# Order of the mixed heads in a vision transformer, fewer filler matmuls, and expert gates spread over 128 partitions

### What is the reference?

```python
for i in range(DEPTH):                       # 4 layers, x: 64 images x 17 tokens x 64
    h = _ln(x, attn_ln_g[i], attn_ln_b[i])
    q, k, v = ...                            # 4 heads of 64
    a = softmax(einsum('bhqd,bhkd->bhqk', q, k) * scale)
    x = x + (a @ v, heads joined) @ Wo[i] + bo[i]
    h = _ln(x, ff_ln_g[i], ff_ln_b[i])
    x = x + gelu(h @ W1[i] + b1[i]) @ W2[i] + b2[i]
...
weights = top-2 of softmax(flat @ router_w.T), normalised      # 9280 tokens x 8
for e in range(8):
    hh = silu(flat @ w1[e].T) * (flat @ w3[e].T)               # 170 hidden
    out = out + weights[:, e:e + 1] * (hh @ w2[e].T)
```

### What was edited?

In the vision phase TensorE's order becomes mix 00, mix 01, mix 10, attend 0, mix 11, turn back 0, attend 1, turn back 1 (half, then quarter). VectorE copies quarter 10 and ScalarE the other three; ScalarE loads the table of the square root between the wide copy of half 0 and the copies of quarter 11. Fillers ahead of some products go. In the expert phase the gated input of odd experts lies on partitions 0 to 63 and that of even ones on 64 to 127, so GpSimd multiplies 128 partitions of 464 elements at a time; weights, gates and their loads are laid out for it, with one load of gate rows more in each block.

```diff
         def project(f, i):
             for q in F2:
-                if not q:
-                    fill(pe, m, 4 * f + 1, 3)
+                if not (q or f):
+                    fill(pe, m, 1, 3)
...
         def scores(f, i):
-            fill(pe, m, 2 if f else 5, 3)
             if f:
+                fill(pe, m, 2, 3)
                 pe.wait_ge(dve_s.sem, dve_s.at("t1", i))
...
         def mix(f, q, i):
             if q:
-                pe.wait_ge(act_s.sem, act_s.at(f"u{f}0", i))
+                mixed_copied(f, 0, i)
             else:
-                fill(pe, m, 4 * f + 2, 5)
+                if not f:
+                    fill(pe, m, 2, 5)
...
         def mlp1(f, i):
-            fill(pe, m, 4 * f + 1, 2)
+            if not f:
+                fill(pe, m, 1, 2)
...
         def mlp2(f, i):
-            fill(pe, m, 1 if f else 5, 2)
+            if f:
+                fill(pe, m, 1, 2)
...
         for i in range(DEPTH):              # TensorE
...
-            for q in F2:
-                for f in F2:
-                    mix(f, q, i)
-            for f in F2:
-                attend(f, i)
-            for f in F2:
-                turn_back(f, i)
+            mix(0, 0, i)
+            mix(0, 1, i)
+            mix(1, 0, i)
+            attend(0, i)
+            mix(1, 1, i)
+            turn_back(0, i)
+            attend(1, i)
+            turn_back(1, i)
...
             exponential(1, i)               # ScalarE
-            for q in F2:
-                for f in F2:
-                    copy_mixed(f, q, i)
-            for f in F2:
-                copy_wide(f, i)
+            copy_mixed(0, 0, i)
+            copy_mixed(0, 1, i)
+            copy_wide(0, i)
+            act.preload_act_table(ACT.Sqrt)
+            copy_mixed(1, 1, i)
+            copy_wide(1, i)
             deviation_mlp(0, i)
...
+        def copy_mixed(i):                  # VectorE, after probabilities(1, i)
+            dve.wait_ge(pe_s.sem, pe_s.at("mixed10", i))
+            for k, p in heads:
+                rows = slice(C * k, C * k + C)
+                u = dve.tensor_scalar(*mixed_rows(1, 0, k, p), W.ag[rows, i:i + 1], W.ab[rows, i:i + 1], ALU.mult, ALU.add)
+            u.then_inc(S.mark("u10"), 1)
...
+    def linear(e):                          # experts
+        return slice(0, C) if e % 2 else slice(C, 2 * C)
...
+            for odd in range(2):
+                one = rows.rearrange("(o j two e) p -> o two j (e p)", o=1, e=NE // 2, two=2)[:, odd]
+                sp.dma_start(gate_rows[s][linear(odd)].rearrange("c j e p -> c j (e p)"), one.broadcast_to([C, JG, NE // 2 * TM])).then_inc(gl[s].sem, 16)
...
-                w, x = wup[:, e, :], gz[s][C:2 * C, e, :]
+                w, gated_rows, plain_rows = wup[:, e, :], linear(e), linear(e + 1)
+                x = gz[s][gated_rows, e // 2, :]
...
-            pe.matmul(ps[0:k, b, 0:N], w[0:C], z[s][0:C], start=True, stop=True)
-            pe.matmul(ps[0:k, b + 1, 0:N], w[C:2 * C], x, start=True, stop=True).then_inc(pe_u.mark(f"up{n}"), 1)
+            pe.matmul(ps[0:k, b, 0:N], w[plain_rows], z[s][plain_rows], start=True, stop=True)
+            pe.matmul(ps[0:k, b + 1, 0:N], w[gated_rows], x, start=True, stop=True).then_inc(pe_u.mark(f"up{n}"), 1)
...
-                pool.tensor_tensor(gz[s][low, 2 * k:2 * k + 2].rearrange("c e (j p) -> c e j p", j=JG),
-                                   z[s][low].rearrange("c (j p) -> c j p", j=JG).unsqueeze(1).broadcast_to([C, 2, JG, TM]),
-                                   gate_rows[s][low, :, 2 * k:2 * k + 2].rearrange("c j e p -> c e j p"), ALU.mult).then_inc(pool_g.mark(f"g{s}{k}"), 1)
+                pool.tensor_tensor(gz[s][:, k].rearrange("c (j p) -> c j p", j=JG), z[s][:].rearrange("c (j p) -> c j p", j=JG),
+                                   gate_rows[s][:, :, k], ALU.mult).then_inc(pool_g.mark(f"g{s}{k}"), 1)
```

More of the change, by code:

```diff
@@ L346 @@
     KT = HID - KF
-    LOADS = 8
+    LOADS = 10
     def __init__(self, nc, stack, landed, dram):
@@ L360, in load @@
         for k, w in enumerate(("ffn_w1", "ffn_w3")):
-            sp.dma_start(self.w13[:, :, k], dram[w][:, 0:KF].rearrange("e k c -> k e c")).then_inc(landed, 16)
+            for odd in range(2):
+                sp.dma_start(self.w13[:, odd::2, (k + odd) % 2], dram[w][odd::2, 0:KF].rearrange("e k c -> k e c")).then_inc(landed, 16)
             sp.dma_start(self.w13_tail[:, :, k], dram[w][:, KF:HID].rearrange("e k c -> k e c")).then_inc(landed, 16)
@@ L679, in vit_phase @@
     X4 = [m.vit_x[:, G * f:G * (f + 1)] for f in F2]
-    fq = [f"{f}{q}" for q in F2 for f in F2]
     both = lambda *names: [f"{n}{f}" for n in names for f in F2]
-    pe_s = Steps(nc, m.whole, "vit_pe", ["h_turned0", "t_proj0", "h_turned1", "scores0", "t_proj1", "scores1"] + [f"mixed{x}" for x in fq] + both("wide", "attended")
+    pe_s = Steps(nc, m.whole, "vit_pe", ["h_turned0", "t_proj0", "h_turned1", "scores0", "t_proj1", "scores1"]
+                 + ["mixed00", "mixed01", "mixed10", "wide0", "mixed11", "attended0", "wide1", "attended1"]
                  + ["f_turned0", "mlp10", "f_turned1", "mlp20", "mlp11", "mlp21"])
-    act_s = Steps(nc, m.whole, "vit_act", ["ha0", "hb0", "t0", "ha1", "hb1"] + both("exp") + [f"u{x}" for x in fq] + both("wide")
+    act_s = Steps(nc, m.whole, "vit_act", ["ha0", "hb0", "t0", "ha1", "hb1"] + both("exp") + ["u00", "u01", "wide0", "u11", "wide1"]
                   + ["std_f0", "hf0", "std_f1", "gelu0", "hf1", "gelu1"])
@@ L689, in vit_phase @@
     soft = lambda f: [f"{n}{f}" for n in ("rsum", "rrecip", "probs", "probs_t")]
-    dve_s = Steps(nc, m.whole, "vit_dve", both("x_bo") + ["max0", "minus0", "t1"] + soft(0) + ["max1", "minus1"] + soft(1)
+    dve_s = Steps(nc, m.whole, "vit_dve", both("x_bo") + ["max0", "minus0", "t1"] + soft(0) + ["max1", "minus1"] + soft(1) + ["u10"]
                   + [n for f in F2 for n in [f"x_attn{f}"] + ln(f) + [f"x_b2_{f}"]] + both("x_mlp"))
@@ L693, in vit_phase, with mixed_rows @@
     dve_f = Steps(nc, m.whole, "vit_dve_ends", ["eps", "gain0", "shift0", "gain1", "shift1"])
+    heads = [(k, p) for k in F2 for p in F2]
+    def mixed_rows(f, q, k, p):
+        rows, h = slice(C * k, C * k + C), 2 * p + k
+        return (mixed[f][rows, p, 4 * q:4 * q + 4, :, 0:NTOK].rearrange("c g j r -> c j g r"),
+                ps[rows, 4 * f:4 * f + 4, 0:4 * H * NTOK].rearrange("c j (g h r) -> c j g h r", g=4, h=H)[:, :, :, h])
     def sync(sp):
@@ L731, in scores, with mixed_copied @@
             mm.then_inc(pe_s.mark(f"scores{f}"), 1)
+        def mixed_copied(f, q, i):
+            S = dve_s if (f, q) == (1, 0) else act_s
+            pe.wait_ge(S.sem, S.at(f"u{f}{q}", i))
         def mix(f, q, i):
             if q:
-                pe.wait_ge(act_s.sem, act_s.at(f"u{f}0", i))
+                mixed_copied(f, 0, i)
             else:
-                fill(pe, m, 4 * f + 2, 5)
+                if not f:
+                    fill(pe, m, 2, 5)
                 pe.wait_ge(dve_s.sem, dve_s.at(f"probs_t{f}", i))
@@ L748, in attend @@
         def attend(f, i):
-            pe.wait_ge(act_s.sem, act_s.at(f"u{f}1", i))
+            mixed_copied(f, 1, i)
             for k in F2:
@@ L850, in copy_mixed @@
             act.wait_ge(pe_s.sem, pe_s.at(f"mixed{f}{q}", i))
-            for k in F2:
+            for k, p in heads:
                 rows = slice(C * k, C * k + C)
[L853 to L857, removed]
+                u = act.activation(*mixed_rows(f, q, k, p), ACT.Identity, bias=W.ab[rows, i:i + 1], scale=W.ag[rows, i:i + 1])
             u.then_inc(act_s.mark(f"u{f}{q}"), 1)
@@ L949, in probabilities @@
             dve.transpose(prT[f][:].rearrange("p k r -> p (k r)"), pr[f][:].rearrange("p k r -> p (k r)")).then_inc(S.mark(f"probs_t{f}"), 1)
+        def copy_mixed(i):
+            dve.wait_ge(pe_s.sem, pe_s.at("mixed10", i))
+            for k, p in heads:
+                rows = slice(C * k, C * k + C)
+                u = dve.tensor_scalar(*mixed_rows(1, 0, k, p), W.ag[rows, i:i + 1], W.ab[rows, i:i + 1], ALU.mult, ALU.add)
+            u.then_inc(S.mark("u10"), 1)
         for f in F2:
@@ L966, in vector @@
             probabilities(1, i)
+            copy_mixed(i)
             for f in F2:
@@ L2921, in both_gates @@
             dve.wait_ge(S.sem, S.at(f"picked{q}"))
-            dve.tensor_tensor(m.gates[:, at], one1[:, at], wide(rs, at), ALU.mult).then_inc(S.mark(f"gates{q}"), 1)
+            odd_last = m.gates[:, at].rearrange("p j (two e) -> p j e two", two=2)
+            dve.tensor_tensor(odd_last, one1[:, at].rearrange("p j (e two) -> p j e two", two=2), rs[:, at].unsqueeze(2).unsqueeze(3).broadcast_to(list(odd_last.shape)),
+                              ALU.mult).then_inc(S.mark(f"gates{q}"), 1)
         square_sum(0)
@@ L2977, in experts_phase @@
     z = [sb(f"ex_z{s}", [2 * C, N]) for s in range(R)]
-    gate_rows = [sb(f"ex_gate_rows{s}", [2 * C, JG, NE, TM]) for s in range(R)]
```

(30 more changed lines are left out.)

### What does the profiler show before the change?

The page is one execution under the profiler, slowest core; times in us unless marked ns, Lnnn a source line. Parts: engine busy times, 40 slices in busy tenths (PEclk is TensorE's granted clock), DMA queues, the critical chain, the costliest instruction groups (busy, mean ns, idle before and its releaser), DMA issues.

```text
span 1711.0 us, 41731 instructions
## 1 busy us (share of the span) xinstructions
PE 1519.4 (89%) x13272; PEld 1053.1 (62%) x13272; DVE 1175.3 (69%) x2465; ACT 840.6 (49%) x1875; POOL 345.2 (20%) x236
## 2 busy tenths in 40 slices
PE   7987788759958899999999975999997769999998
PEld 4654455436534788888888843788886634434443
DVE  6954565564644577777777747699996737666665
ACT  2424544415615577777777622355554434444443
POOL 1020000000010000000000000454544057656651
PEclk9968888768978799999999987799996579999999
DMA  9913000000054422222222582001000185665560
GB/s 180 170 37 113 2 2 1 1 8 0 2 124 99 85 69 61 68 65 65 66 63 68 202 302 71 22 21 24 21 17 19 39 162 120 124 132 115 114 135 9
DMA packets 187539, 128.26 MB, mean 75 GB/s; under 512 B 88248, under 2 KB 173352, under 8 KB 185960
## 3 DMA queue, kind: packets, MB, share of 16 engines
q1 hardware_dynamic: 187464, 127.27, 32.6%
HBM read 93.39 MB, written 33.56 MB: 74 GB/s over the span
## 4 chain that ended last, share of the span: by engine, by line
PE 66%; DVE 21%; issue 6%; ACT 4%; SPq 2%; DMA 2%; DVEq 0%; ACTq 0%; POOL 0%; POOLq 0%
PE banks L3115 10%; PE banks L1962 9%; PE banks L1931 6%; PE banks L3128 6%; PE banks L1943 4%; PE banks L1957 2%; DVE ca_sc L2653 2%; PE banks L393 2%; DVE ca_rows L2664 2%; PE banks L2161 2%; PE banks L1913 2%; DVE ca_mx L2648 2%; DVE ex_hid L3230 2%; PE banks L2784 2%; DVE xsum L573 2%
## 5 line engine op out<-in xcount | busy, mean ns | idle before, releaser
L3187 ACT ACTIVATE ex_silu<-banks 128x464 f32<-128x464 f32 (+2 forms) x220 | 122.5, 557 | 182.2 <-PE banks L3116 175.4
L3253 POOL TENSOR_TENSOR ex_gz<-ex_z,ex_gate_rows 64x928 f32<-64x928 f32 x80 | 180.1, 2279 | 101.7 <-DMA ex_gate_rows<-gates_d 99.5
L2055 DVE TENSOR_REDUCE jo_max<-banks 116x4 f32<-116x580 f32 x160 | 121.8, 761 | 80.2 <-PE banks L1931 80.2
L2714 POOL TENSOR_TENSOR ca_k<-ca_t 128x290 f32<-128x290 f32 x32 | 25.7, 803 | 702.4 <-DVE ca_t L2640 702.4
L1962 PE MATMUL banks<-jo_v,jo_pt 128*116 128x65 f32 x1280 | 165.2, 272 | 0.0
L3115 PE MATMUL banks<-ex_z,ex_wup 64*128 64x464 f32 x320 | 151.4, 574 | 10.8 <-issue 10.8
L1962 PEld LDWEIGHTS banks<-jo_v,jo_pt 128*116 128x116 f32 x1280 | 143.5, 182 | 21.4 <-issue 0.5
L3116 PE MATMUL banks<-ex_gz,ex_wup 64*128 64x464 f32 x320 | 151.4, 574 | 0.0
L3223 DVE TENSOR_TENSOR ex_hid<-banks,ex_silu 128x464 f32<-128x464 f32 x160 | 100.6, 635 | 67.2 <-ACT ex_silu L3187 65.2
L2059 DVE TENSOR_TENSOR jo_sc<-banks,jo_max 116x580 f32<-116x580 f32 x160 | 121.8, 761 | 10.9
L1931 PE MATMUL banks<-jo_x,jo_q 64*116 64x145 f32 x1280 | 123.4, 312 | 1.0 <-ACT jo_q L2002 1.0
(11 more groups left out here) (459 smaller groups left out, 3389.2 us busy)
## 6 DMA issues: line engine op xcount, KB each, us to landing
po_cx<-ctx_d SPq DMA_DIRECT2D x64, 290.0 KB, 5.3
ex_gate_rows<-gates_d SPq DMA_DIRECT2D x20, 928.0 KB, 7.1
ctx_d<-jo_ctx SPq DMA_DIRECT2D x64, 280.0 KB
img<-in_x SPq DMA_DIRECT2D x96, 128.0 KB, 6.3
ex_gate_tail<-gates_d SPq DMA_DIRECT2D x160, 76.1 KB
jo_x<-xt_d SPq DMA_DIRECT2D x128, 36.2 KB, 2.1
ca_z<-zt_d SPq DMA_DIRECT2D x64, 72.5 KB, 2.2
ex_z<-zt_d SPq DMA_DIRECT2D x40, 116.0 KB, 2.6
```

The lines of the kernel that those rows point to most:

```text
L2055: dve.tensor_reduce(mx[u][:].rearrange("p (j r) -> p j r", r=2), scored, X, ALU.max).then_inc(dve_sc.mark(f"max{n}"), 1)
L3187: act.activation(silu[n % 3][0:k], ps[0:k, 2 * (n % 3), 0:N], ACT.Silu).then_inc(act_s.mark(f"s{n}"), 1)
L3253: pool.tensor_tensor(gz[s][low, 2 * k:2 * k + 2].rearrange("c e (j p) -> c e j p", j=JG), z[s][low].rearrange("c (j p) -> c j p", j=JG).un ...
```

### How long did it take before?

| what | value |
|---|---|
| time, median of 3 runs | 1712.21 us (1711.81 to 1713.1) |
| profiled execution: own time, span | 1712.8 us, 1711.0 us |
| TensorE matmuls busy | 1519.4 us (89%) |
| VectorE busy | 1175.3 us (69%) |
| ScalarE busy | 840.6 us (49%) |
| GpSimd busy | 345.2 us (20%) |
| granted TensorE clock, mean | 0.899 of full speed |

### What did the forecast say?

The prediction took ScalarE to hold up the middle of each vision layer and TensorE to limit the experts. Four layers at 4 us gave 16 us, the experts 5 us: 1712 − 16 − 5 = 1691 us, range 1680 to 1704.

### What happened to the run time?

New time over old: 0.984, so faster.

The changed kernel takes 1685.31 us (1680.7 to 1687.9, four runs) where the kernel before takes 1712.01 us: 26.7 us less, a ratio of 0.984 with a 95% interval of 0.9822 to 0.9859. The prediction's 1691 us lies 5.7 us above it, and its range holds it. The profiled execution took 1684.73 us, its span is 1682.9 us (before: 1711.0), and GpSimd's busy time fell from 345.2 to 261.9 us.

The account below looks back on a forecast made before the run.

Parts of the forecast that it names:

- Fillers in the softmax's path: Vision layer: fillers ahead of half 1's projection and before the scores delay the softmax; removing them gives about 1 us a layer.
- Half 0 first and copies on two engines: Middle of a vision layer: half 0's residual starts some 4 us earlier, but ScalarE's order leaves 2.5 us a layer.
- Fillers ahead of half 0's second MLP product: Vision layer's MLP: two fillers of 0.93 us delay the next layer; removing them gives 0.6 us a layer.
- Fewer fillers may lower the clock: Vision layer: fewer fillers could lower the clock, 0.81 over this layer, and eat part of the 16 us.
- Experts: Expert blocks: halved GpSimd products shorten VectorE's L3230 waits, giving 4 us over 20 blocks and about 1 us at the start.
- Swapped rows for odd experts: Expert blocks: matmuls meeting on the same rows lose four 0.39 us passes a block, costing 31 us; slower overall had 0.09.

### Why the prediction came near, and which of its steps failed

The changed kernel gained 26.7 us, 1712.01 to 1685.31. Two causes carry it. In the vision phase (17.9 us by the profiles; two more profiles of the same vision code gave 13.9 and 16.1) the largest term is TensorE's clock in the MLP: the stretch from half 0's GELU to its residual fell from 5.58 to 3.15 us in the second layer, over half of the 4.47 us that this layer lost, as the granted clock rose from 0.68 to 1.00. In the experts (8.1 us) GpSimd's products became half as long, and VectorE's product of two SBUF operands no longer waits long enough to hold up TensorE.

- **Fillers in the softmax's path, forecast 1 us a layer: right.** The fillers ahead of half 0's scores and half 1's projection gave 0.64 + 0.58 = 1.22 us; with the order alone changed, neither stretch moved.
- **Half 0 first and copies on two engines, forecast 2.5 us a layer: mis-sized, 0.83 us.** Half 0's residual did come early: in the second layer it started 10.52 us after the transposition of half 1's probabilities instead of 13.28, where the forecast had some 4 us. But ScalarE's program has half 1's wide copy ahead of half 0's square root. The sum of squares was ready at 205.50, the wide copy ended at 207.44 after a product of 3.10 us, and the root started at 207.46. The forecast named that order and priced too little for it, and the clock is part of the price: the two products with Wv·Wo took 3.68 and 3.10 us at granted clocks of 0.50 and 0.60, while with only the order changed the first of them took 1.94 us at 1.00. Over the stretch from those probabilities to the square root the clock was 0.70 before and 0.61 after, so the low clock went in part from the MLP into these products.
- **Fillers ahead of half 0's second MLP product, forecast 0.6 us a layer: the step that failed, 2.43 us.** The forecast took the fillers' own duration only. At the full clock these are worth some 0.14 us: the stretch took 2.97 us with every filler in it and 2.83 us without. With just the fillers removed and the order as before, that stretch fell to 2.83 us in every layer (1699.13 us against 1714.69); with just the order changed and every filler in place it fell to 2.97 us in every layer (1693.33 us). With only the MLP's own fillers removed it fell to 2.83 us in three layers and stayed at 5.2 us in the first, with the same code, where the clock over the 7 us before had been 0.53 and not 0.76. So the term is the clock on arrival, and fewer fillers and the new order each suffice to raise it.
- **Fewer fillers may lower the clock, the forecast's second risk: true in the new order, hidden in the sum.** Over the second layer the granted clock was 0.81 before and 0.83 after (0.80 and 0.86 in two more profiles of that vision code). But with only the order changed it was 0.90, and with only the fillers removed 0.87: removing them raised the clock in the old order and lowered it in the new one. In the second layer this cost 0.25 us (16.07 and 3.15 us to the square root and from GELU to residual, against 16.00 and 2.97 with the fillers in place), less than the 1.22 us that they gave.
- **Experts, forecast 4 us for the blocks and 1 us at the start: 8.1 and 1.4 us.** That the waits of VectorE's tail product would shorten was right. The bound on what this gives back was wrong: it took TensorE's 15.54 busy us of a block as a floor. The blocks fell to 15.31 us, and two of the nineteen steps before had already been 15.31 us. The ends of overlapping matmuls are modelled in the profile, so their busy time is no floor. With the old layout and GpSimd's products cut in two, blocks took the same 290.4 us for nineteen steps (1704.3 us against 1710.17), and with every product made twice in the new layout again 290.4 us. So the cause is the length of a single product, not GpSimd's work and not the layout.
- **Swapped rows for odd experts, the strongest way to slower: no pass was lost.** In the profile after, the plain and gated matmuls of neighbouring units still start in pairs, 0.39 us apart.

The sum, 21 us against 26.7, came near by luck in the vision phase: the term of half 0's earlier residual (1.7 us a layer too much) cancelled that of the fillers before the MLP's product (1.8 us a layer too little), and most of the remaining miss came from the experts.

How VectorE waits is read from single instructions. Before, a tail product began while a product of GpSimd ran, and ended 0.50 us after the end of that one:

```profile
1431.62 2.16 POOL L3253 TENSOR_TENSOR ex_gz<-ex_z,ex_gate_rows 64x928 f32<-64x928 f32 x1
```
```profile
1431.74 2.54 DVE L3230 TENSOR_TENSOR ex_hid<-ex_gated,ex_gate_tail 126x464 f32<-126x464 f32 x1
```

So did all 37 tail products of over 0.7 us before and all 17 after: each ended 0.50 us behind the end of a GpSimd product. The longest fell from 2.64 to 1.68 us as a GpSimd product fell from a median of 2.16 to 1.18 us; the shortest take 0.64 us in both. VectorE's products with one operand in PSUM stayed at 0.62 to 0.64 us throughout. The Trainium skill, "SBUF — State Buffer", section "Who interferes with whom", states that a VectorE instruction with two SBUF inputs contends with a GpSimd instruction that reads SBUF, and that the ports they share are an exclusive lock. The traces agree, by the 0.50 us just named.

What stays open is why the clock rose ahead of the MLP's GELU in one kernel and not in another with the same wait of TensorE. Before, and with the fillers alone removed, TensorE sat idle for the same 3.34 us ahead of the MLP's first transposition; before:

```profile
214.49 1.91 PE L705 MATMUL banks<-ident,v_xh 128*64 128x128 f32 x8 [3.34 <-DVE v_xh L912]
```

and with the fillers removed:

```profile
211.76 1.92 PE L705 MATMUL banks<-ident,v_xh 128*64 128x128 f32 x8 [3.34 <-DVE v_xh L915]
```

Both begin it at the low clock; the one stays there past the GELU, the other is at 2.4 GHz by then. The moment of the fall goes with it. Of the sixteen layers that the four profiles with the old order hold, nine were still at the low clock at the GELU, and in these it had fallen 0.84 to 1.25 us ahead of that transposition; in the other seven it had fallen 0.34 to 0.69 us ahead. But no run here shifted the layer in time without changing its work, so that the arrival time alone decides was not shown.

### What carries over to other kernels?

Where TensorE waits for a VectorE product of two SBUF operands, cut GpSimd's instructions short, by more partitions or by more instructions: here a hold-up of about 1 us was free and one of 2 us cost 0.4 us a block, whatever GpSimd's total. Price a filler by the clock of the work behind it, read from the granted clock of that stretch, and not by its own duration: taking the same fillers out raised the clock of a layer in one order of work (0.81 to 0.87) and lowered it in another (0.90 to 0.83). And before a busy share is called a floor, look for the shortest period that the trace has.

### What did the runs show of the hardware that was not expected?

- The same code of the MLP took 5.2 us in one layer and 2.83 us in the next of one kernel: the granted clock was 0.65 and 1.00 in the stretch, and 0.53 and 0.76 over the 7 us ahead of it.
- GpSimd's product of 128 partitions x 464 elements took 1.18 us (median) and that of 64 partitions x 464 elements 1.17 us, against 2.16 us for 64 x 928: its time goes by elements per partition.
- GpSimd at 10.25 us of work in a block of 15.3 us and at 5.3 us gave the same block.
- A VectorE product of two SBUF operands that began during a GpSimd product ended 0.50 us after it, in all 37 long cases before and all 17 after.
